# Other places and banks for norm turns, weight parts and bias rows, and the first batch's MLP directly behind the last attention averages

## Chip, cores and metric

One core of a Trainium2 chip runs the whole kernel. The time is the device time in microseconds: 1188.44 as the median of three runs (1187.24 to 1192.88).

## What is computed

```python
attn_in = _adaln(x, cond, ln1_w, ln1_b, g1_w, g1_b, b1_w, b1_b)      # x: 4 x 512 x 256
x = _attn(attn_in, attn_in, sa_wq, sa_wkv, sa_wo, sa_bo) + x         # 16 heads of 64, rotary q and k
cross_in = _adaln(x, cond, ln1_w, ln1_b, g1_w, g1_b, b1_w, b1_b)
ctx_n = _ln(context, ca_lnc_w, ca_lnc_b)                             # context: 4 x 512 x 192
x = _attn(cross_in, ctx_n, ca_wq, ca_wkv, ca_wo, ca_bo) + x
ffn_in = _adaln(x, cond, ln2_w, ln2_b, g2_w, g2_b, b2_w, b2_b)
h = jax.nn.gelu(ffn_in @ ff_w1 + ff_b1, approximate=False)           # 1024 wide
x = h @ ff_w2 + ff_b2 + x
```

All is in float32, and most products are sums of three matmuls over high and low parts of their factors.

## The kernel before

Attention runs as 64 periods, one for each pair of heads of one batch and layer (`PAIRS`). In a period TensorE makes the scores of pair p and the maxima's products of pair p + 1 by turns, then the averages of pair p, then projects queries and keys of a later pair, and in even and odd periods the output or the values. Norms are spread over periods: statistics on VectorE, rows on ScalarE, turning by TensorE transposes, scale and high part on ScalarE, low part on GpSimd. PSUM has eight banks (`ps`): scores take banks 0 to 3, the peaks' products 4 to 7, sums bank 0, averages bank 1, projections 3 to 6, turns bank 1 (6 for the last norm) and 7. Behind the last pair three more periods run, with the division, the last output projection and the norm of batch 2; then come four MLPs of eight blocks each, with the norm of batch 3 between the first two.

Of the kernel before, what the change touches and what calls it, by code (L numbers as in the profile page):

```python
# [10 lines left out]
NB = 4  # L11
# [27 lines left out]
def build(nc, x_d, ctx_d, pack_d, cond_d, ada_d, cols_d, ctxln_d, rows_d, w1_d, w2_d, rope_d, out_d):  # L39
    stack = ExitStack()  # L40
    with stack:
# [73 lines left out]
        sum_ps = ps[:, 0, :]  # L115
        o_ps = sum_ps
        av_ps = ps[:, 1, :]
        job_ps = (ps[:, 3, :], ps[:, 4, :])
        side_ps = (ps[:, 5, :], ps[:, 6, :])

        def ln_ps(n, r):
            return ps[:, (6 if n == LAST else 1, 7)[r], :]
# [88 lines left out]
        norm_at[norm_of(X, 2, 2)] = (PAIRS - 1, PAIRS, PAIRS + 1, False)  # L211
# [3 lines left out]
        low_in = {at[2] + 1: n for n, at in norm_at.items()}  # L215
# [42 lines left out]
        def norm_split(eng, n, r):  # L258
            kind, b, _ = order[n]
            rows = source(n)[1]  # L260
            high, low = (xn_hi, xn_lo) if kind == X else (ctx_hi, ctx_lo)
            eng.wait_ge(ln_scaled, 2 * n + r + 1)
            eng.tensor_tensor(low[0:rows, b, r, :], y[0:rows, r, :], high[0:rows, b, r, :], ALU.subtract)\
               .then_inc(ln_split, 1)

# [83 lines left out]
        def _(pool):  # L349
# [40 lines left out]
            def period(p):  # L390
                if p in low_in:
                    norm_split(pool, low_in[p], 0)
                    norm_split(pool, low_in[p], 1)
                if is_pair(p):
                    add_probs(p, 1)
                    add_probs(p, 2)
                n = stats_in.get(p)
                if n is not None and norm_at[n][3]:
                    refine_rstd(pool, n)
                if is_pair(p):  # L400
                    add_probs(p, 3)
                if n is not None and not norm_at[n][3]:
                    refine_rstd(pool, n)
                if is_job(p + 4):
                    rotate(p + 4)
                n = rows_in_period.get(p)
                if n is not None and order[n][0] == X:
                    add_bias(n)
# [3 lines left out]
            for p in range(FIRST, PAIRS + 3):  # L412
                period(p)
            add_bias(LAST)

        @block.scalar
        def _(act):
# [66 lines left out]
            def guess_inverse(g):  # L484
                act.wait_ge(summed, g + 1)
                if g > 0:
                    act.wait_ge(inverted, g)
                act.activation(inv[:, :], sum_ps, ACT.Ln).then_inc(logged, 1)
                act.wait_ge(logged, g + 1)
                act.activation(inv[:, :], inv[:, :], ACT.Exp, scale=-1.0).then_inc(guessed, 1)  # L490
# [13 lines left out]
            def high_o(g):  # L504
# [3 lines left out]
                act.copy(o_hi[:, g % 2, :], o_ps).then_inc(o_high, 1)  # L508
# [19 lines left out]
            def period(p):  # L528
# [6 lines left out]
                if is_pair(p + 2):  # L535
                    high_qk(p + 2)
                n = stats_in.get(p)
# [10 lines left out]
                keeps_v = p % 2 == 1 and is_quad(u + 1)  # L548
                for r in range(2):
                    if p in turned_in:  # L550
                        norm(turned_in[p], r)
                    if keeps_v:
                        keep_v(u + 1, r)
# [3 lines left out]
                if p in split_in:  # L557
                    split_weights(*split_in[p])
# [10 lines left out]
            act.copy(rope[:, :, :], ps[:, 1:3, :]).then_inc(rope_kept, 1)  # L569
# [10 lines left out]
            for p in range(FIRST, PAIRS + 3):  # L580
                period(p)

            def mlp(b):
                for f in range(FT):
                    act.wait_ge(hid_mm, 8 * b + f + 1)
                    if f >= 4:
                        act.wait_ge(hid_split, 8 * b + f - 3)
                    act.activation(hid[:, f % 4, :], ps[:, f % 4, :], ACT.Gelu,
                                   bias=cols[:, 8 * KT + f:8 * KT + f + 1]).then_inc(hid_ready, 1)

            guess_rstd(LAST)
            norm_rows(LAST)
            mlp(0)
            norm(LAST, 0)
            norm(LAST, 1)
            for b in range(1, NB):
                mlp(b)

        @block.tensor
        def _(pe):  # L600
# [10 lines left out]
            def turn_rope():  # L611
                pe.wait_ge(const_ready, 6)
                pe.wait_ge(rope_wide, 2)
                for s in range(2):
                    for tt in range(TT):
                        mm = pe.transpose(ps[:, 1 + s, tt * 128:(tt + 1) * 128],
# [8 lines left out]
            def norm(n, r):  # L625
                rows = source(n)[1]
                if r == 0:
                    pe.wait_ge(ln_rows, TT * (n + 1))
                    p = norm_at[n][2] if n in norm_at else -1
                    if p > 0:  # L630
                        pe.wait_ge(av_kept, min(p + 1, PAIRS))
# [40 lines left out]
            def project_out(u, r):  # L672
# [4 lines left out]
                if u == QUADS - 1:  # L677
                    pe.wait_ge(o_added, 2 * (u - 1) + r + 1)
                for t in range(2):
                    cut = slice((2 * r + t) * 128, (2 * r + t + 1) * 128)  # L680
                    for a in range(2):
                        c = slice(a * D, (a + 1) * D)
                        mm = parts(side_ps[r][:, t * D:(t + 1) * D], o_hi[:, a, cut], o_lo[:, a, cut],
# [10 lines left out]
            def score(g, kt):  # L694
                if kt == 0:
# [6 lines left out]
                    if g - 1 in turned_in:  # L702
                        pe.wait_ge(ln_scaled, 2 * turned_in[g - 1] + 1)
# [36 lines left out]
            def total(g):  # L740
# [3 lines left out]
                else:  # L744
                    pe.wait_ge(o_low, g)
                for h in range(2):
                    mm = pe.matmul(sum_ps[DH * h:DH * h + DH, :], ones[:, :], acc[:, g % 2, h, :], start=True, stop=True)  # L747
# [15 lines left out]
            def period(p):  # L763
# [11 lines left out]
                if is_pair(p + 1):  # L775
                    pe.wait_ge(maxed, 4 * (p + 1) + 4)
                if is_job(p + 4):
                    project(p + 4)
                n = turned_in.get(p)
                if n is not None:  # L780
                    norm(n, 0)
                    norm(n, 1)
# [9 lines left out]
            norm(0, 1)  # L792
            modulate(0)
            modulate(1)
            for p in range(FIRST, PAIRS + 3):
                period(p)

            def mlp(b):
                pe.wait_ge(ln_split, 2 * (norm_of(X, 2, 0) + b) + 2)

                def hidden(f):
                    if f >= 4:
                        pe.wait_ge(hid_ready, 8 * b + f - 3)
                    cut = slice(f * 128, (f + 1) * 128)
                    for kt in range(KT):
                        mm = parts(ps[:, f % 4, :], w1_hi[:, kt, cut], w1_lo[:, kt, cut],
# [15 lines left out]

                for f in range(3):
                    hidden(f)
                pe.wait_ge(ffw_split, 8)
                for f in range(FT):
# [14 lines left out]
        def _(dve):  # L841
# [46 lines left out]
            def split_weights(w, m):  # L888
                dve.wait_ge(w_high, 4 * w + m + 1)
                if m < 2:  # L890
                    for kt in range(KT):
                        c = slice(kt * D, (kt + 1) * D)
                        split = dve.tensor_tensor(w_lo[:, m, c].rearrange("p (e a f) -> p e a f", e=2, a=4),  # L893
                                                  w_raw[:, m, c].rearrange("p (a e f) -> p e a f", e=2, a=4),
                                                  w_hi[:, m, c].rearrange("p (e a f) -> p e a f", e=2, a=4),
                                                  ALU.subtract)
                    split.then_inc(w_split, 1)
                else:
                    dve.tensor_tensor(w_lo[:, m, :], w_raw[:, m, :], w_hi[:, m, :], ALU.subtract)\
                       .then_inc(w_split, 1)  # L900

# [6 lines left out]
            def normalise(g):  # L908
                dve.wait_ge(guessed, g + 1)
                dve.scalar_tensor_tensor(o_ps, sum_ps, -1.0, inv[:, :], ALU.mult, ALU.mult).then_inc(corrected, 1)  # L910
# [6 lines left out]
            def low_o(g):  # L917
                dve.wait_ge(o_high, g + 1)
                dve.tensor_tensor(o_lo[:, g % 2, :], o_ps, o_hi[:, g % 2, :], ALU.subtract).then_inc(o_low, 1)  # L919
# [15 lines left out]
            def add_out(u, r):  # L935
# [5 lines left out]
                dve.tensor_tensor(rows, side_ps[r].rearrange("p (t d) -> p t d", d=D), rows, ALU.add)\  # L941
# [10 lines left out]
            def period(p):  # L952
# [20 lines left out]
                if p in split_in:  # L973
                    split_weights(*split_in[p])
# [6 lines left out]
            split_weights(0, 0)  # L981
            split_weights(0, 1)
# [4 lines left out]
            split_weights(0, 2)  # L987
            split_weights(0, 3)
            for p in range(FIRST, PAIRS + 3):
                period(p)  # L990

            def mlp(b):
                for f in range(FT):
                    dve.wait_ge(hid_ready, 8 * b + f + 1)
                    if f >= 4:
                        dve.wait_ge(y_step, 8 * b + f - 3)
                    dve.tensor_copy(hid_hi[:, f % 4, :], hid[:, f % 4, :]).then_inc(hid_rounded, 1)
                    dve.wait_ge(hid_rounded, 8 * b + f + 1)
                    dve.tensor_tensor(hid_lo[:, f % 4, :], hid[:, f % 4, :], hid_hi[:, f % 4, :], ALU.subtract)\
                       .then_inc(hid_split, 1)  # L1000
# [85 lines left out]
```

## Time and profile before

| what | before |
|---|---|
| median of three runs | 1188.44 us |
| profiled execution's own time | 1189.7 us |
| its span | 1187.9 us |
| TensorE matmuls busy | 1109.8 us (93%) |
| VectorE busy | 873.6 us (74%) |
| ScalarE busy | 635.6 us (54%) |
| GpSimd busy | 717.4 us (60%) |
| mean granted clock of TensorE | 0.982 |

A part of the page gives 40 slices of the span, with the busy tenths of each engine and the clock that TensorE was granted:

```profile
PE   3589999999999999989999999999999999885998
DVE  1467887878788877877778877788788778755443
ACT  2346556565656555556765555555555555675321
POOL 1368677766676666578887666666666666773000
PEclk9789999999999999999999999999999999997999
```

PE is TensorE, DVE VectorE, ACT ScalarE, POOL GpSimd. Each slice is 29.7 us. A matmul's end is modelled, so neighbours overlap in the records. Averages over the span mix the attention periods with the short stretch between attention and MLP, which has to be read by itself.

### The profile page before, as it was taken

How to read it: one execution, taken by the hardware profiler on the slowest of the kernel's cores; microseconds unless marked ns; L12 is line 12 of the kernel's file. 1: busy time of each engine (PE TensorE's matmuls, PEld its weight loads, DVE VectorE, ACT ScalarE, POOL GpSimd, SP SyncE). 2: the span in 40 equal slices, each digit the busy share in tenths (PEclk: the TensorE clock that was granted, in tenths of full speed). 3: DMA queues.
4: the chain of work that ended last, by engine and by line, in shares of the span. 5: the costliest groups of instructions: out<-in, count | busy, mean ns of one | idle time of the engine just before them, and what ended most of it. 6: DMA issues, size and time to landing. Idle time of an engine off the chain costs nothing.

```text
span 1187.9 us, 18656 instructions
## 1 busy us (share of the span) xinstructions
PE 1109.8 (93%) x6888; PEld 787.2 (66%) x6888; DVE 873.6 (74%) x1068; ACT 635.6 (54%) x893; POOL 717.4 (60%) x454
## 2 busy tenths in 40 slices
PE   3589999999999999989999999999999999885998
PEld 3366666676666667666666666666666666564997
DVE  1467887878788877877778877788788778755443
ACT  2346556565656555556765555555555555675321
POOL 1368677766676666578887666666666666773000
PEclk9789999999999999999999999999999999997999
DMA  5112112221112111201112111211121112110001
GB/s 173 36 36 73 37 37 50 55 66 29 48 30 72 36 37 36 68 23 32 37 46 59 34 34 35 64 32 34 36 68 37 37 36 63 28 37 1 19 18 36
DMA packets 65689, 52.36 MB, mean 44 GB/s; under 512 B 29120, under 2 KB 48576, under 8 KB 65344
## 3 DMA queue, kind: packets, MB, share of 16 engines
q1 hardware_dynamic: 63712, 49.59, 16.7%
q10 hardware_dynamic: 1888, 1.59, 0.4%
q8 instruction: 55, 0.90, 0.3%
q14 instruction: 34, 0.28, 0.1%
HBM read 15.22 MB, written 2.10 MB: 15 GB/s over the span
## 4 chain that ended last, share of the span: by engine, by line
PE 79%; DVE 11%; ACT 4%; issue 4%; POOL 1%; DMA 1%; SPq 0%; ACTq 0%; POOLq 0%; DVEq 0%
PE ps L759 16%; PE ps L621 12%; PE ps L623 10%; PE ps L622 10%; PE ps L747 5%; PE ps L737 5%; PE ps L712 4%; DVE neg_max L906 4%; PE ps L819 4%; PE ps L718 4%; PE ps L714 4%; PE ps L716 3%; DVE w_lo L893 2%; PE ps L634 1%; ACT z L440 1%
## 5 line engine op out<-in xcount | busy, mean ns | idle before, releaser
L482 ACT ACTIVATE probs<-ps 128x1024 f32<-128x1024 f32 x256 | 262.0, 1026 | 211.4 <-PE ps L718 189.6
L906 DVE TENSOR_REDUCE neg_max<-ps 128x2 f32<-128x1024 f32 x256 | 299.1, 1219 | 56.9 <-PE ps L737 56.9
L371 POOL TENSOR_TENSOR acc<-acc,probs 128x1024 f32<-128x1024 f32 x128 | 308.4, 2409 | 18.4 <-ACT probs L482 0.4
L759 PE MATMUL ps<-probs,v 128*64 128x512 f32 x1024 | 230.7, 592 | 0.0
L379 POOL TENSOR_TENSOR eo<-tmp 128x512 f32<-128x512 f32 x64 | 92.4, 1443 | 210.8 <-DVE tmp L932 207.3
L366 POOL TENSOR_TENSOR acc<-probs 128x1024 f32<-128x1024 f32 x64 | 152.9, 2389 | 85.8 <-ACT probs L482 85.7
L759 PEld LDWEIGHTS ps<-probs,v 128*64 128x64 f32 x1024 | 73.6, 137 | 145.7 <-issue 145.7
L932 DVE TENSOR_TENSOR tmp<-ps,rope 128x1024 f32<-128x1024 f32 x128 | 150.5, 1214 | 6.7 <-PE ps L623 6.6
L621 PE MATMUL ps<-xn_hi,w_hi 128*128 128x512 f32 x256 | 110.1, 430 | 12.8 <-issue 6.4
L737 PE MATMUL ps<-hi 64*128 64x512 f32 x512 | 109.8, 419 | 11.2 <-DVE neg_max L906 8.5
L712 PE MATMUL ps<-max_rows,pick 64*128 64x512 f32 x512 | 109.5, 420 | 0.4 <-ACT probs L482 0.2
L623 PE MATMUL ps<-xn_hi,w_lo 128*128 128x512 f32 x256 | 104.4, 408 | 0.0
L622 PE MATMUL ps<-xn_lo,w_hi 128*128 128x512 f32 x256 | 104.2, 407 | 0.0
L718 PE MATMUL ps<-hi,lo 64*128 64x512 f32 x512 | 103.9, 395 | 0.0
L714 PE MATMUL ps<-hi 64*128 64x512 f32 x512 | 102.7, 392 | 0.0
L716 PE MATMUL ps<-lo,hi 64*128 64x512 f32 x512 | 102.1, 389 | 0.0
L737 PEld LDWEIGHTS ps<-hi 64*128 64x128 f32 x512 | 80.8, 306 | 32.1 <-DVE neg_max L906 21.5
L923 DVE TENSOR_TENSOR lo<-lo,hi 128x1024 fp32r<-128x1024 f32 x64 | 84.9, 1327 | 12.3 <-ACT hi L496 12.3
L621 PEld LDWEIGHTS ps<-xn_hi,w_hi 128*128 128x128 f32 x256 | 50.2, 196 | 58.8 <-issue 47.5
L621 PE MATMUL ps<-w_hi,o_hi 128*128 128x256 f32 x256 | 72.4, 283 | 12.0 <-DVE o_lo L919 9.0
L380 POOL TENSOR_TENSOR eo<-tmp 128x512 f32<-128x512 f32 x64 | 83.2, 1300 | 0.0
L919 DVE TENSOR_TENSOR o_lo<-ps,o_hi 128x512 fp32r<-128x512 f32 x64 | 44.3, 692 | 52.1 <-ACT o_hi L508 52.1
(109 smaller groups left out, 2182.6 us busy)
## 6 DMA issues: line engine op xcount, KB each, us to landing
lo<-eo SPq DMA_DIRECT2D x512, 64.0 KB, 2.0
w_raw<-pack_dram SPq DMA_DIRECT2D x16, 192.0 KB, 3.3
x<-x_dram SPq DMA_DIRECT2D x4, 512.0 KB, 10.5
w_raw<-pack_dram SPq DMA_DIRECT2D x8, 256.0 KB, 4.0
max_rows<-neg_max SPq DMA_DIRECT2D x128, 2.0 KB, 2.0
w_raw<-w_dram SPq DMA_DIRECT2D x2, 1024.0 KB, 5.8
out<-x SPq DMA_DIRECT2D x4, 512.0 KB, 2.9
ctx_in<-ctx_dram SPq DMA_DIRECT2D x4, 384.0 KB, 3.5
```

Source lines behind the costliest of these rows:

```text
L366: pool.tensor_tensor(acc[:, g % 2, :, :], probs[:, 0, :, :], probs[:, 1, :, :], ALU.add)\
L371: pool.tensor_tensor(acc[:, g % 2, :, :], acc[:, g % 2, :, :], probs[:, i, :, :], ALU.add).then_inc(added, 1)
L482: act.activation(probs[:, i, :, :], score_ps(i), ACT.Exp, scale=SCALE).then_inc(exped, 1)
L621: pe.matmul(out, a_hi, b_hi, start=first, stop=False)
L622: pe.matmul(out, a_hi, b_lo, start=False, stop=False)
L623: return pe.matmul(out, a_lo, b_hi, start=False, stop=last)
L712: pe.matmul(out[:, h, :], pick[half[h], :], max_rows[half[h], :], start=True, stop=False)
L718: mm = pe.matmul(out[:, h, :], k_lo[half[h], cut], q_hi[half[h], :], start=False, stop=True)
L737: mm = pe.matmul(out[:, h, :], hi[half, g % 2, 0, cut], hi[half, g % 2, 1, :], start=True, stop=True)
L759: mm = pe.matmul(av_ps[DH * h:DH * h + DH, :], v[:, u % 2, kt, c:c + DH], probs[:, kt, h, :], start=(kt == 0), stop=(kt == TT - 1))
L906: dve.tensor_reduce(neg_max[:, g % 2, :, i], peak_ps(i), AX.X, ALU.max, negate=True).then_inc(maxed, 1)
L932: dve.tensor_tensor(tmp[:, e, :, :], job_ps[e].unsqueeze(1).broadcast_to([128, 2, N]), rope[:, :, :], ALU.mult).then_inc(roped, 1)
```

## The change

Score, sum and turn banks: a norm turns into bank 2 (6 for the last two norms) and 7, not into bank 1 and 7, and doesn't wait for the kept averages; the sum of the last pair goes to bank 6, the last output projection to banks 7 and 6. Turns stand ahead of the projection of queries and keys, or, for norms made in a single period, between the two halves of the value projection. High weight parts are copied earlier in ScalarE's period; low weight parts are made by GpSimd, not VectorE, ahead of its rotation, and the bias rows are added there too, three periods after the statistics. The rotation table turns through banks 5 and 6, not 1 and 2. The three periods behind the last pair are gone: the first MLP starts behind the last averages, and the last sum, its division, the last output projection and the norms of batches 2 and 3 stand between blocks of the first two MLPs. `low_weights` is the old `split_weights` of VectorE with the engine as a parameter.

```diff
-        sum_ps = ps[:, 0, :]
-        o_ps = sum_ps
+
+        def sum_ps(g):
+            return ps[:, 6 if g == PAIRS - 1 else 0, :]
+
         av_ps = ps[:, 1, :]
         job_ps = (ps[:, 3, :], ps[:, 4, :])
         side_ps = (ps[:, 5, :], ps[:, 6, :])
+        last_ps = (ps[:, 7, :], ps[:, 6, :])
 
         def ln_ps(n, r):
-            return ps[:, (6 if n == LAST else 1, 7)[r], :]
+            return ps[:, (6 if n >= LAST - 1 else 2, 7)[r], :]
...
-        norm_at[norm_of(X, 2, 2)] = (PAIRS - 1, PAIRS, PAIRS + 1, False)
+        norm_at[norm_of(X, 2, 2)] = (PAIRS - 1, None, None, False)
         stats_in = {at[0]: n for n, at in norm_at.items()}
         rows_in_period = {at[1]: n for n, at in norm_at.items()}
         turned_in = {at[2]: n for n, at in norm_at.items()}
-        low_in = {at[2] + 1: n for n, at in norm_at.items()}
+        low_in = {at[2] + 1: n for n, at in norm_at.items() if at[2]}
+        bias_in = {at[0] + 3: n for n, at in norm_at.items() if at[1] is not None and order[n][0] == X}
 
...
+        def low_weights(eng, w, m):
+            eng.wait_ge(w_high, 4 * w + m + 1)
...
+                if p in split_in:
+                    low_weights(pool, *split_in[p])
+                if p in bias_in:
+                    add_bias(bias_in[p])
                 if is_job(p + 4):
                     rotate(p + 4)
-                n = rows_in_period.get(p)
-                if n is not None and order[n][0] == X:
-                    add_bias(n)
...
-            add_bias(LAST)
+            for n in (LAST - 2, LAST - 1, LAST):
+                norm_split(pool, n, 0)
+                norm_split(pool, n, 1)
+                add_bias(n)
...
                     guess_inverse(p - 1)
                 if is_pair(p + 2):
                     high_qk(p + 2)
+                if p in split_in:
+                    split_weights(*split_in[p])
                 n = stats_in.get(p)
                 at_once = n is not None and norm_at[n][3]
                 if at_once:
...
+                turned = turned_in.get(p)
+                turned_late = turned is not None and norm_at[turned][3]
+                if turned is not None and not turned_late:
+                    norm(turned, 0)
+                    norm(turned, 1)
+                if p % 2 == 1 and is_quad(u + 1):
+                    keep_v(u + 1, 0)
+                if turned_late:
+                    norm(turned, 0)
+                if p % 2 == 1 and is_quad(u + 1):
+                    keep_v(u + 1, 1)
+                if turned_late:
+                    norm(turned, 1)
...
-                if p in split_in:
-                    split_weights(*split_in[p])
...
+            def gelu(b, f):
+                act.wait_ge(hid_mm, 8 * b + f + 1)
+                if f >= 4:
+                    act.wait_ge(hid_split, 8 * b + f - 3)
+                act.activation(hid[:, f % 4, :], ps[:, (f + 3) % 4, :], ACT.Gelu,
+                               bias=cols[:, 8 * KT + f:8 * KT + f + 1]).then_inc(hid_ready, 1)
...
+            norm_rows(LAST - 1)
+            gelu(0, 0)
+            gelu(0, 1)
+            gelu(0, 2)
+            act.preload_act_table_set("natural_log_exp_and_others")
+            guess_inverse(PAIRS - 1)
+            gelu(0, 3)
+            high_o(PAIRS - 1)
+            gelu(0, 4)
+            gelu(0, 5)
+            norm(LAST - 1, 0)
+            norm(LAST - 1, 1)
+            gelu(0, 6)
+            gelu(0, 7)
+            act.preload_act_table_set("natural_log_exp_and_others")
             guess_rstd(LAST)
+            gelu(1, 0)
             norm_rows(LAST)
-            mlp(0)
+            for f in range(1, 5):
+                gelu(1, f)
             norm(LAST, 0)
             norm(LAST, 1)
-            for b in range(1, NB):
-                mlp(b)
+            for f in range(5, FT):
+                gelu(1, f)
+            for b in range(2, NB):
+                for f in range(FT):
+                    gelu(b, f)
...
                 if r == 0:
                     pe.wait_ge(ln_rows, TT * (n + 1))
-                    p = norm_at[n][2] if n in norm_at else -1
-                    if p > 0:
-                        pe.wait_ge(av_kept, min(p + 1, PAIRS))
                 out = ln_ps(n, r)
...
-                if u == QUADS - 1:
-                    pe.wait_ge(o_added, 2 * (u - 1) + r + 1)
+                out = last_ps[r] if u == QUADS - 1 else side_ps[r]
...
-                    if g - 1 in turned_in:
-                        pe.wait_ge(ln_scaled, 2 * turned_in[g - 1] + 1)
+                if kt == 1 and g - 1 in turned_in:
+                    pe.wait_ge(ln_scaled, 2 * turned_in[g - 1] + 1)
...
-                    pe.wait_ge(o_low, g)
+                    pe.wait_ge(o_added, 2 * (QUADS - 1))
                 for h in range(2):
-                    mm = pe.matmul(sum_ps[DH * h:DH * h + DH, :], ones[:, :], acc[:, g % 2, h, :], start=True, stop=True)
+                    mm = pe.matmul(sum_ps(g)[DH * h:DH * h + DH, :], ones[:, :], acc[:, g % 2, h, :], start=True, stop=True)
...
+                at_once = n is not None and norm_at[n][3]
+                if n is not None and not at_once:
+                    norm(n, 0)
+                    norm(n, 1)
                 if is_job(p + 4):
                     project(p + 4)
-                n = turned_in.get(p)
-                if n is not None:
-                    norm(n, 0)
-                    norm(n, 1)
                 if p % 2 == 0 and is_quad(u - 1):
                     project_out(u - 1, 0)
                     project_out(u - 1, 1)
                 if p % 2 == 1 and is_quad(u + 1):
                     project_v(u + 1, 0)
+                if at_once:
+                    norm(n, 0)
+                    norm(n, 1)
+                if p % 2 == 1 and is_quad(u + 1):
                     project_v(u + 1, 1)
 
             turn_rope()
             norm(0, 0)
...
+                    if b == 0 and f == 1:
+                        pe.wait_ge(o_low, PAIRS - 1)
+                    if b == 0 and f == 2:
+                        pe.wait_ge(av_kept, PAIRS)
+                        pe.wait_ge(ln_scaled, 2 * (LAST - 1))
...
+                def blocks(first, last):
+                    for f in range(first, last):
+                        if f + 3 < FT:
+                            hidden(f + 3)
+                        down(f)
+
                 for f in range(3):
                     hidden(f)
-                pe.wait_ge(ffw_split, 8)
-                for f in range(FT):
-                    if f + 3 < FT:
-                        hidden(f + 3)
-                    down(f)
+                if b == 0:
+                    total(PAIRS - 1)
+                    pe.wait_ge(ffw_split, 8)
+                    blocks(0, 3)
+                    project_out(QUADS - 1, 0)
+                    project_out(QUADS - 1, 1)
+                    blocks(3, 5)
+                    pe.wait_ge(o_added, 2 * QUADS)
+                    norm(LAST - 1, 0)
+                    norm(LAST - 1, 1)
+                    blocks(5, FT)
+                elif b == 1:
+                    blocks(0, 4)
+                    pe.wait_ge(ln_scaled, 2 * LAST)
+                    norm(LAST, 0)
+                    norm(LAST, 1)
+                    blocks(4, FT)
+                else:
+                    blocks(0, FT)
 
             pe.wait_ge(ffw_split, 4)
-            pe.wait_ge(o_added, 2 * QUADS)
-            pe.wait_ge(ln_scaled, 2 * LAST)
-            mlp(0)
-            norm(LAST, 0)
-            norm(LAST, 1)
-            for b in range(1, NB):
+            pe.wait_ge(o_added, 2 * (QUADS - 1))
+            for b in range(NB):
                 mlp(b)
...
-                if p in split_in:
-                    split_weights(*split_in[p])
...
+            for f in range(3):
+                split_hid(0, f)
+            normalise(PAIRS - 1)
+            split_hid(0, 3)
+            low_o(PAIRS - 1)
+            split_hid(0, 4)
+            add_out(QUADS - 1, 0)
+            add_out(QUADS - 1, 1)
+            split_hid(0, 5)
             norm_stats(LAST)
+            split_hid(0, 6)
+            split_hid(0, 7)
+            add_y(0)
             refine_rstd(dve, LAST)
-            mlp(0)
-            norm_split(dve, LAST, 0)
-            norm_split(dve, LAST, 1)
             for b in range(1, NB):
-                mlp(b)
+                for f in range(FT):
+                    split_hid(b, f)
+                add_y(b)
 
```

## Rows read from the trace of the kernel before

**Rows 1.** TensorE's waits between 100 and 1055 us: releaser, total, times, longest.

```profile
PE ps L634 <- ACT av L502: 9.7, 6, 2.4
PE ps L737 <- DVE neg_max L906: 6.9, 7, 2.2
```

**Rows 2.** Timeline behind the last averages: start, length, what, idle before and releaser.

```profile
1068.59 1.06 PE L634 MATMUL ps<-ident,z 128*128 128x128 f32 x8 [1.32 <-ACT av L502]
...
1079.65 0.58 PE L621 MATMUL ps<-w_hi,o_hi 128*128 128x256 f32 x1 [8.98 <-DVE o_lo L919]
...
1088.85 0.76 PE L621 MATMUL ps<-xn_hi,w_hi 128*128 128x512 f32 x1 [3.08 <-POOL xn_lo L263]
```

**Rows 3.** Chain of waits in the MLPs: start, length, what.

```profile
1091.74 0.43 PE ps L621
...
1115.27 0.23 PE ps L621
...
1120.88 1.43 PE ps L819 x12
```

More of the change, by code:

```diff
@@ L264, in norm_split @@
                .then_inc(ln_split, 1)
+        def low_weights(eng, w, m):
+            eng.wait_ge(w_high, 4 * w + m + 1)
+            if m < 2:
+                for kt in range(KT):
+                    c = slice(kt * D, (kt + 1) * D)
+                    split = eng.tensor_tensor(w_lo[:, m, c].rearrange("p (e a f) -> p e a f", e=2, a=4),
+                                              w_raw[:, m, c].rearrange("p (a e f) -> p e a f", e=2, a=4),
+                                              w_hi[:, m, c].rearrange("p (e a f) -> p e a f", e=2, a=4),
+                                              ALU.subtract)
+                split.then_inc(w_split, 1)
+            else:
+                eng.tensor_tensor(w_lo[:, m, :], w_raw[:, m, :], w_hi[:, m, :], ALU.subtract)\
+                   .then_inc(w_split, 1)
         block = stack.enter_context(nc.Block())
@@ L403, in period @@
                     refine_rstd(pool, n)
+                if p in split_in:
+                    low_weights(pool, *split_in[p])
+                if p in bias_in:
+                    add_bias(bias_in[p])
                 if is_job(p + 4):
                     rotate(p + 4)
-                n = rows_in_period.get(p)
-                if n is not None and order[n][0] == X:
-                    add_bias(n)
             pool.wait_ge(rows_in, 16)
             add_bias(0)
-            for p in range(FIRST, PAIRS + 3):
+            for p in range(FIRST, PAIRS):
                 period(p)
-            add_bias(LAST)
+            for n in (LAST - 2, LAST - 1, LAST):
+                norm_split(pool, n, 0)
+                norm_split(pool, n, 1)
+                add_bias(n)
         @block.scalar
@@ L487, in guess_inverse @@
                     act.wait_ge(inverted, g)
-                act.activation(inv[:, :], sum_ps, ACT.Ln).then_inc(logged, 1)
+                act.activation(inv[:, :], sum_ps(g), ACT.Ln).then_inc(logged, 1)
                 act.wait_ge(logged, g + 1)
@@ L507, in high_o @@
                     act.wait_ge(o_projected, 2 * (g // 2))
-                act.copy(o_hi[:, g % 2, :], o_ps).then_inc(o_high, 1)
+                act.copy(o_hi[:, g % 2, :], sum_ps(g)).then_inc(o_high, 1)
             def keep_v(u, r):
@@ L547, in period @@
                     guess_rstd(n)
[L548 to L553, printed above, removed]
+                turned = turned_in.get(p)
[11 more added lines that the diff above has]
+                    norm(turned, 1)
                 n = rows_in_period.get(p)
@@ L568, in _ @@
             act.wait_ge(rope_turned, 1)
-            act.copy(rope[:, :, :], ps[:, 1:3, :]).then_inc(rope_kept, 1)
+            act.copy(rope[:, :, :], ps[:, 5:7, :]).then_inc(rope_kept, 1)
             split_weights(0, 1)
@@ L579, in _ @@
             act.wait_ge(ada_step, 2 * ADA_STEPS)
-            for p in range(FIRST, PAIRS + 3):
+            for p in range(FIRST, PAIRS):
                 period(p)
-            def mlp(b):
-                for f in range(FT):
[L585 to L589, printed above, removed]
+            def gelu(b, f):
[19 more added lines that the diff above has]
+            act.preload_act_table_set("natural_log_exp_and_others")
             guess_rstd(LAST)
+            gelu(1, 0)
             norm_rows(LAST)
-            mlp(0)
+            for f in range(1, 5):
+                gelu(1, f)
             norm(LAST, 0)
             norm(LAST, 1)
-            for b in range(1, NB):
-                mlp(b)
+            for f in range(5, FT):
[3 more added lines that the diff above has]
+                    gelu(b, f)
         @block.tensor
@@ L615, in turn_rope @@
                     for tt in range(TT):
-                        mm = pe.transpose(ps[:, 1 + s, tt * 128:(tt + 1) * 128],
+                        mm = pe.transpose(ps[:, 5 + s, tt * 128:(tt + 1) * 128],
                                           eo[:, s, tt * 128:(tt + 1) * 128], ident[:, :])
@@ L682, in project_out @@
                         c = slice(a * D, (a + 1) * D)
-                        mm = parts(side_ps[r][:, t * D:(t + 1) * D], o_hi[:, a, cut], o_lo[:, a, cut],
+                        mm = parts(out[:, t * D:(t + 1) * D], o_hi[:, a, cut], o_lo[:, a, cut],
                                    w_hi[:, 3, c], w_lo[:, 3, c], a == 0, a == 1)
@@ L776, in period @@
                     pe.wait_ge(maxed, 4 * (p + 1) + 4)
+                n = turned_in.get(p)
+                at_once = n is not None and norm_at[n][3]
+                if n is not None and not at_once:
+                    norm(n, 0)
+                    norm(n, 1)
                 if is_job(p + 4):
                     project(p + 4)
-                n = turned_in.get(p)
-                if n is not None:
-                    norm(n, 0)
-                    norm(n, 1)
                 if p % 2 == 0 and is_quad(u - 1):
@@ L792, in _ @@
             norm(0, 1)
+            pe.wait_ge(rope_kept, 1)
             modulate(0)
             modulate(1)
-            for p in range(FIRST, PAIRS + 3):
+            for p in range(FIRST, PAIRS):
                 period(p)
@@ L803, in hidden @@
                         pe.wait_ge(hid_ready, 8 * b + f - 3)
+                    if b == 0 and f == 1:
[3 more added lines that the diff above has]
+                        pe.wait_ge(ln_scaled, 2 * (LAST - 1))
                     cut = slice(f * 128, (f + 1) * 128)
                     for kt in range(KT):
-                        mm = parts(ps[:, f % 4, :], w1_hi[:, kt, cut], w1_lo[:, kt, cut],
+                        mm = parts(ps[:, (f + 3) % 4, :], w1_hi[:, kt, cut], w1_lo[:, kt, cut],
                                    xn_hi[:, b, kt, :], xn_lo[:, b, kt, :], kt == 0, kt == KT - 1)
@@ L821, in down @@
                     mm.then_inc(y_step, 1)
+                def blocks(first, last):
[3 more added lines that the diff above has]
+                        down(f)
                 for f in range(3):
                     hidden(f)
-                pe.wait_ge(ffw_split, 8)
-                for f in range(FT):
-                    if f + 3 < FT:
-                        hidden(f + 3)
-                    down(f)
-            pe.wait_ge(ffw_split, 4)
-            pe.wait_ge(o_added, 2 * QUADS)
-            pe.wait_ge(ln_scaled, 2 * LAST)
-            mlp(0)
-            norm(LAST, 0)
-            norm(LAST, 1)
-            for b in range(1, NB):
+                if b == 0:
[15 more added lines that the diff above has]
+                    blocks(4, FT)
+                else:
+                    blocks(0, FT)
+            pe.wait_ge(ffw_split, 4)
+            pe.wait_ge(o_added, 2 * (QUADS - 1))
+            for b in range(NB):
                 mlp(b)
@@ L886, in norm_stats @@
                 dve.tensor_scalar(var_eps[:, :], mean_var[:, :, 1], EPS, None, ALU.add).then_inc(ln_step, 1)
[L888 to L900, printed above, removed]
             def peak(g, i):
@@ L909, in normalise @@
                 dve.wait_ge(guessed, g + 1)
-                dve.scalar_tensor_tensor(o_ps, sum_ps, -1.0, inv[:, :], ALU.mult, ALU.mult).then_inc(corrected, 1)
+                o_ps = sum_ps(g)
+                dve.scalar_tensor_tensor(o_ps, o_ps, -1.0, inv[:, :], ALU.mult, ALU.mult).then_inc(corrected, 1)
                 dve.wait_ge(corrected, g + 1)
@@ L918, in low_o @@
                 dve.wait_ge(o_high, g + 1)
-                dve.tensor_tensor(o_lo[:, g % 2, :], o_ps, o_hi[:, g % 2, :], ALU.subtract).then_inc(o_low, 1)
+                dve.tensor_tensor(o_lo[:, g % 2, :], sum_ps(g), o_hi[:, g % 2, :], ALU.subtract).then_inc(o_low, 1)
             def low_qk(g):
@@ L940, in add_out @@
                 rows = x[:, b, 2 * r:2 * r + 2, :]
-                dve.tensor_tensor(rows, side_ps[r].rearrange("p (t d) -> p t d", d=D), rows, ALU.add)\
+                out = last_ps[r] if u == QUADS - 1 else side_ps[r]
+                dve.tensor_tensor(rows, out.rearrange("p (t d) -> p t d", d=D), rows, ALU.add)\
                    .then_inc(o_added, 1)
@@ L980, in _ @@
             refine_rstd(dve, 0)
-            split_weights(0, 0)
-            split_weights(0, 1)
+            low_weights(dve, 0, 0)
+            low_weights(dve, 0, 1)
             modulate(0)
@@ L986, in _, with split_hid, add_y @@
             modulate(1)
-            split_weights(0, 2)
-            split_weights(0, 3)
-            for p in range(FIRST, PAIRS + 3):
+            low_weights(dve, 0, 2)
+            low_weights(dve, 0, 3)
+            for p in range(FIRST, PAIRS):
                 period(p)
[L992 to L1000, printed above, removed]
+            def split_hid(b, f):
+                dve.wait_ge(hid_ready, 8 * b + f + 1)
+                if f >= 4:
+                    dve.wait_ge(y_step, 8 * b + f - 3)
+                dve.tensor_copy(hid_hi[:, f % 4, :], hid[:, f % 4, :]).then_inc(hid_rounded, 1)
+                dve.wait_ge(hid_rounded, 8 * b + f + 1)
+                dve.tensor_tensor(hid_lo[:, f % 4, :], hid[:, f % 4, :], hid_hi[:, f % 4, :], ALU.subtract)\
+                   .then_inc(hid_split, 1)
+            def add_y(b):
                 dve.wait_ge(biased, 2 * NB + b + 1)
```

## The prediction

> TensorE bounds the kernel in the attention part: between 100 and 1055 us its listed waits for others are few. Six waits of norm turns for the kept averages cost 9.7 us, seven waits of peak matmuls for VectorE's maxima 6.9 us [rows 1]. The turns' new bank 2 needs no kept averages, so most of the 9.7 us goes. Moving the low weight parts to GpSimd takes work out of VectorE ahead of the maxima; I expect about a third of the 6.9 us back. GpSimd has slack, since it mostly waits for VectorE ahead of its rotations. Together about 9 us, less 1 us for waits that turn up elsewhere: 8 us.
>
> The end of attention is a serial chain. TensorE's averages end near 1067.3; it waits 1.32 us for the last-but-two norm's turn, 8.98 us for the last averages' division and split, and 3.08 us for the next norm's low part [rows 2]: 13.4 us beside some gaps, 21.5 us in all up to the MLP at 1088.85. Now the first batch's MLP starts right behind the averages and the chain runs beneath it. It also starts at the lower clock: a 512-column matmul takes 0.43 us there, 0.23 later [rows 3].
>
> What is given back: TensorE can do four hidden blocks, about 6 to 9 us, and then waits for ScalarE, which has the norm of batch 1, the w2 copies, the rows of batch 2 and a table change ahead of its first Gelu: some 3 us. The norms of batches 2 and 3 now stand between Gelus: two stalls of TensorE of 2 to 3.5 us, about 5 together. The output projection (2.8 us at full clock, 5.1 here), and the turns remain. Of the 21.5 us, 7 of work remain, 3 and 5 are lost again, leaving 6 to 8 us. Sum: 1188.4 - 8 - 7 = 1173 us.
>
> The strongest way to the other side: Gelus, table changes, norms and the division in one ScalarE order starve TensorE by 8 us more in each of the first two MLPs while the clock falls, and the late weight splits on GpSimd delay rotations by 6 us; then 1195 us.
>
> Predicted: 1173 us, range 1163 to 1183; faster by over 0.5% 0.88, within 0.5% 0.07, slower 0.05.

## The result and the profile after

The changed kernel takes 1169.34 us (median of four runs, 1169.1 to 1171.3) against 1188.65 us for the kernel before in the same comparison (1187.24 to 1192.88): a ratio of 0.983, interval 0.980 to 0.985, or 19.3 us less. Its profiled execution has a span of 1167.3 us.

The 40 slices of the page after, in the same order as before:

```profile
PE   3589999999999999999999999999999999987898
DVE  2578787878788777877888777777777878756443
ACT  3346556565656555566675555555555555676311
POOL 1368787777777776688888777777777676672200
PEclk9789999999999999999999999999999999999989
```

GpSimd's busy time rose from 717.4 to 778.6 us, VectorE's fell from 873.6 to 854.2. The dip of TensorE between attention and MLP (`885998` at the end of its row before) has become a shallower, longer one (`987898`).

TensorE's waits between 100 and 1055 us, which answer to [rows 1] (releaser, total, times, longest):

```profile
PE ps L782 <- DVE x L1001: 5.3, 5, 1.5
PE ps L670 <- issue: 3.0, 2, 1.5
PE ps L757 <- ACT probs L504: 1.2, 6, 0.2
```

The waits for kept averages and, in this stretch, those for maxima are gone. Waits of peak matmuls for VectorE's sum of the output (`x`) are new.

The timeline of the change, TensorE's rows that answer to [rows 2]:

```profile
1050.53 0.47 PE L670 MATMUL ps<-xn_hi,w_hi 128*128 128x512 f32 x1 [0.52 <-ACT xn_hi L476]
1056.48 0.50 PE L670 MATMUL ps<-xn_hi,w_hi 128*128 128x512 f32 x1 [3.31 <-DVE w_lo L1009]
1081.83 0.58 PE L875 MATMUL ps<-w_hi,hid_hi 128*128 128x256 f32 x1 [5.82 <-DVE hid_lo L1056]
1110.15 0.58 PE L875 MATMUL ps<-w_hi,hid_hi 128*128 128x256 f32 x1 [4.42 <-DVE hid_lo L1056]
```

Before, TensorE waited 1.32 + 8.98 + 3.08 = 13.4 us in the end of the kernel [rows 2]; now it waits 0.52 + 3.31 + 5.82 + 4.42 = 14.1 us there. The clock, which answers to [rows 3], in the chain of waits of the change:

```profile
1081.83 4.69 PE ps L875 x24
...
1087.21 0.24 PE ps L670
...
1092.11 1.44 PE ps L875 x12
...
1110.15 7.18 PE ps L875 x36
```

24 down matmuls right behind the stall of 5.8 us take 0.195 us each on average, later ones 0.12: the granted clock is 0.66 from 1081.8 to 1087.0 us. It is 0.59 from 1110.1 to 1117.4 us, behind the stall of 4.4 us, but 1.00 from 1056.0 to 1064.0 us, behind that of 3.3. Against 0.12 us each the two groups lose 1.8 and 2.9 us, 4.7 in all. Before, 24 matmuls of the last output projection took 5.1 us instead of 2.9, and the first 15 of the MLP 6.0 instead of 3.5, again 4.7 us in all. The first MLP's start at half clock [rows 3] is gone, but the loss to the clock has only moved behind the two long stalls.

Where the 20.6 us between the two spans come from is read best from one instruction that every period has, the sum of a pair over its keys. The sum of pair 62, right ahead of the last averages, starts here in the kernel before and after (timeline, TensorE):

```profile
1062.77 0.65 PE L747 MATMUL ps<-acc,ones 128*64 128x512 f32 x2 [0.27 <-ACT probs L482]
```

```profile
1041.69 0.65 PE L792 MATMUL ps<-acc,ones 128*64 128x512 f32 x2 [0.29 <-ACT probs L504]
```

It comes 21.1 us earlier. From there to the end of the span the kernel before needs 1187.9 - 1062.8 = 125.1 us and the changed one 1167.3 - 1041.7 = 125.6. In the traces the gain lies in attention, and the new end brings nothing. The table gives the time from sum to sum, in us, for both and for the experiments below. Pairs 11 to 18 and 19 to 26 hold the context norms' last turns and plain periods, 27 to 34 the norms of cross-attention.

| kernel | start to sum 10 | 10 to 18 | 18 to 26 | 26 to 34 | 34 to 42 | 42 to 62 | 62 to end |
|---|---|---|---|---|---|---|---|
| before | 248.8 | 126.3 | 124.9 | 135.6 | 122.5 | 304.6 | 125.1 |
| change | 246.2 | 122.5 | 121.6 | 132.1 | 120.6 | 298.7 | 125.6 |
| attention's changes, old end | 246.2 | 122.5 | 121.8 | 132.1 | 121.0 | 299.2 | 130.0 |
| weight parts alone | 245.4 | 122.5 | 122.1 | 134.3 | 121.0 | 300.2 | 125.8 |
| turns alone | 249.3 | 130.8 | 128.9 | 136.1 | 122.6 | 302.2 | 124.4 |
| low parts early on VectorE | 246.2 | 122.9 | 122.1 | 140.4 | 121.2 | 300.3 | 125.9 |
| late bias additions | 244.8 | 122.5 | 121.6 | 132.1 | 120.5 | 298.8 | 120.4 |
| Gelus first | 245.5 | 122.5 | 121.9 | 132.2 | 120.6 | 298.6 | 114.1 |

### The profile page after: what moved, and what is told of

It is laid out like the page before. It is cut to its first block, busy times and chain, and to the rows that moved or that the text cites. A ratio compares the mean times of both kernels' runs of the same rounds, so it can differ in the third digit from the quotient of the medians.

```text
span 1167.3 us, 18656 instructions
## 1 busy us (share of the span) xinstructions
PE 1102.5 (94%) x6888; PEld 790.5 (68%) x6888; DVE 854.2 (73%) x1024; ACT 640.0 (55%) x897; POOL 778.6 (67%) x498
## 4 chain that ended last, share of the span: by engine, by line
PE 82%; DVE 7%; ACT 5%; issue 3%; DMA 1%; SPq 1%; POOL 1%; ACTq 0%; DVEq 0%; POOLq 0%
PE ps L804 16%; PE ps L670 11%; PE ps L672 10%; PE ps L671 10%; PE ps L757 6%; PE ps L792 5%; PE ps L782 5%; PE ps L763 5%; PE ps L759 5%; PE ps L761 5%; PE ps L875 4%; DVE tmp L991 1%; ACT xn_hi L476 1%; SPq L325 1%; DVE lo L982 1%
## 5 line engine op out<-in xcount | busy, mean ns | idle before, releaser
L964 DVE TENSOR_REDUCE neg_max<-ps 128x2 f32<-128x1024 f32 x256 | 303.0, 1226 | 83.7 <-PE ps L782 82.9
L397 POOL TENSOR_TENSOR eo<-tmp 128x512 f32<-128x512 f32 x64 | 92.6, 1447 | 144.9 <-DVE tmp L991 141.5
L982 DVE TENSOR_TENSOR lo<-lo,hi 128x1024 fp32r<-128x1024 f32 x64 | 95.6, 1494 | 12.3 <-ACT hi L518 12.3
L969 DVE SCALAR_TENSOR_TENSOR ps<-ps,inv 128x512 f32<-128x512 f32 x64 | 44.6, 697 | 57.1 <-ACT inv L512 57.1
L536 ACT COPY v<-ps 128x512 f32<-128x512 f32 x64 | 37.5, 588 | 89.2 <-PE ps L672 89.1
```

The costliest lines, as they stand in the source:

```text
L964: dve.tensor_reduce(neg_max[:, g % 2, :, i], peak_ps(i), AX.X, ALU.max, negate=True).then_inc(maxed, 1)
```

## What held TensorE before, in one period

The timeline of the kernel before around 692 us, VectorE, GpSimd and TensorE (a period in which a weight part is split):

```profile
691.37 1.29 POOL L379 TENSOR_TENSOR eo<-tmp 128x512 f32<-128x512 f32 x1 [3.43 <-DVE tmp L932]
692.61 1.29 POOL L380 TENSOR_TENSOR eo<-tmp 128x512 f32<-128x512 f32 x1
...
692.74 1.72 DVE L899 TENSOR_TENSOR w_lo<-w_raw,w_hi 128x512 fp32r<-128x512 f32 x1
...
695.15 0.39 PE L718 MATMUL ps<-hi,lo 64*128 64x512 f32 x2
695.65 0.62 PE L737 MATMUL ps<-hi 64*128 64x512 f32 x2
```

The low part takes 1.72 us, though the same form takes 0.69 elsewhere. It meets GpSimd's addition, which ends at 692.61 + 1.29 = 693.90, and ends 0.56 us behind it. Only then can VectorE take the maxima of the next pair, the third peak matmul pair waits for them, and TensorE's pairs, 0.23 us apart elsewhere, show a step of 0.50 here. The row has no bracket: a wait this short isn't in the list of waits. But the period takes 15.5 us, and the neighbours without a split 15.0 to 15.1.

Here the high part was ready in time. For 14 of the 28 low parts it wasn't: VectorE stood idle 1.1 to 3.5 us until ScalarE's copy was made, as at 739.09 us (VectorE's waits of the kernel before, 100 to 1035 us; then its timeline):

```profile
DVE w_lo L893 <- ACT w_hi L471: 17.7, 7, 3.5
DVE w_lo L899 <- ACT w_hi L475: 12.8, 7, 2.1
```

```profile
739.09 1.02 DVE L899 TENSOR_TENSOR w_lo<-w_raw,w_hi 128x512 fp32r<-128x512 f32 x1 [2.14 <-ACT w_hi L475]
```

That period takes 15.5 us too. So a low part could end late for two reasons, GpSimd's addition beside it and ScalarE's late copy ahead of it, and the change takes away both.

The place of the first rows, around 692 us before, looks like this after the change (timeline, GpSimd and VectorE):

```profile
673.67 2.29 POOL L281 TENSOR_TENSOR w_lo<-w_raw,w_hi 128x512 fp32r<-128x512 f32 x1
677.14 1.29 POOL L397 TENSOR_TENSOR eo<-tmp 128x512 f32<-128x512 f32 x1 [1.18 <-DVE tmp L991]
...
679.20 1.23 DVE L964 TENSOR_REDUCE neg_max<-ps 128x2 f32<-128x1024 f32 x1 [0.66 <-PE ps L782]
```

GpSimd makes the part in time in which it waited for VectorE's rotation products, and is free again when these come. VectorE now waits for the peak matmul, not the reverse.

## Experiments

### The attention changes with the old end

All changes of attention, with the three periods behind the last pair and the four MLPs as before.

```diff
 # the kernel before, with
+    low weight parts on GpSimd, high parts early on ScalarE
+    norm turns in bank 2, new order, no wait for av_kept
+    bias_in = {at[0] + 3: n for n, at in norm_at.items() if order[n][0] == X}
 # and unchanged:
     for p in range(FIRST, PAIRS + 3):
         period(p)
```

> The attention part's changes (weight parts, norm turns and their bank, bias rows) with the end of the kernel before. My theory from the two traces: the last pair's first averages begin 21.1 us earlier after the change (1041.7 against 1062.8 us), and from there to the end both kernels need the same (125.6 and 125.1 us), so the whole gain lies in attention: 1167 to 1170 us, no slower than the full change by more than 1 us. Rival (the prediction's split): attention brings 8 us and the new end 7 to 10 us, so this kernel takes 1177 to 1181 us.

Measured: 1172.71 us against 1189.92, ratio 0.9845 (0.9817 to 0.9874). The interval overlaps that of the full change, so the runs give the new end at most a few us, and the rival's 1177 to 1181 is out. But the time is also above the theory's 1167 to 1170. The trace shows why: sum 62 starts at 1042.7, but the old end takes 130.0 us here, not 125.1. The bias addition now meets the low parts of `w2`, the second MLP weight. VectorE's row for these four, and the wait of the last output projection:

```profile
1051.91 5.44 DVE L975 TENSOR_TENSOR w_lo<-w_raw,w_hi 128x512 fp32r<-128x512 f32 x4 [3.31 <-ACT w_hi L542]
```

```profile
1060.83 0.58 PE L644 MATMUL ps<-w_hi,o_hi 128*128 128x256 f32 x1 [11.01 <-DVE o_lo L945]
```

The four took 3.16 us before, and the wait was 8.98 us [rows 2]. A wait of 2.7 us for the first MLP's low part (`hid_lo`) is new as well. Ahead of it a step of the last norm's statistics on VectorE takes 2.31 us instead of 0.16 beside another bias addition; that this makes the wait isn't shown. So next to its own attention the new end is worth some 4 us in the trace; next to the kernel before, nothing.

### The weight parts alone

```diff
@@ ScalarE's period
                     high_qk(p + 2)
+                if p in split_in:
+                    split_weights(*split_in[p])
@@ GpSimd's period
+                if p in split_in:
+                    low_weights(pool, *split_in[p])
                 if is_job(p + 4):
                     rotate(p + 4)
@@ VectorE's period, behind add_out
-                if p in split_in:
-                    split_weights(*split_in[p])
```

> The kernel before with one part of the change: low weight parts on GpSimd ahead of its rotation, high parts copied earlier on ScalarE. Theory A: each of the 28 low parts made by VectorE held back the next period's maxima and so TensorE by some 0.3 to 0.5 us; without them 28 x 0.4 = 11 us go: about 1177 us (1174 to 1180). Rival (the prediction): only a third of the 6.9 us listed as waits for maxima comes back: 1186 us.

Measured: 1174.29 us against 1189.92, ratio 0.9861 (0.9833 to 0.9889): 15.6 us less by the medians, 16.5 by the ratio. Its waits between 100 and 1055 us:

```profile
PE ps L650 <- ACT av L518: 12.2, 7, 2.4
PE ps L637 <- issue: 3.0, 2, 1.5
```

No wait for maxima is left. The seven waits for kept averages are all still there (over the whole span 12.2 us against 11.1 before), yet the kernel is as fast as with all of attention's changes. Theory A holds, and its 11 us were too low: periods in which a norm and a weight part meet lose more than 0.4 us (the period up to sum 11 takes 17.9 us before and 16.0 here). Period by period, 19 get shorter by 0.3 to 0.5 us, 7.6 us in all, and of these the list of waits before shows a single 0.15 us. The six that hold the other listed waits for maxima, 6.8 us, get shorter by 9.9 us in all. One period without a weight part gets shorter by 1.5 us, and a few in the stretch from 26 to 34 get longer. The edit moves ScalarE's copies as well as the low parts, and no run moves the copies alone.

### The turns alone

```diff
-            return ps[:, (6 if n == LAST else 1, 7)[r], :]
+            return ps[:, (6 if n == LAST else 2, 7)[r], :]
@@ TensorE's norm
-                    p = norm_at[n][2] if n in norm_at else -1
-                    if p > 0:
-                        pe.wait_ge(av_kept, min(p + 1, PAIRS))
@@ and the new order of turns on TensorE and ScalarE, and the table's banks
```

> The kernel before with the other part: norm turns in bank 2 without the wait for the kept averages, ahead of the projections or between the value projections, rotation table in banks 5 and 6; weights and bias rows as before. Theory A: the waits for the kept averages (9.7 us) mostly go, 7 to 9 us in all: 1179 to 1182 us. Rival: the turns only move, and their bank now holds back the next scores: 1185 us or more.

Measured: 1194.0 us against 1189.92, ratio 1.0033 (1.0020 to 1.0045): on the rival's side, and slower than before. The waits for kept averages are gone, and larger ones for maxima stand in their place (waits, 100 to 1075 us; then timelines of TensorE, VectorE and GpSimd at the largest):

```profile
PE ps L741 <- DVE neg_max L916: 13.0, 6, 4.0
```

```profile
267.98 0.81 PE L741 MATMUL ps<-hi 64*128 64x512 f32 x2 [4.03 <-DVE neg_max L916]
...
261.76 5.03 DVE L903 TENSOR_TENSOR w_lo<-w_raw,w_hi 128x256 fp32r<-128x256 f32 x2 [2.85 <-ACT w_hi L471]
...
261.49 2.72 POOL L263 TENSOR_TENSOR ctx_lo<-z,ctx_hi 96x512 fp32r<-96x512 f32 x2
264.17 2.34 POOL L366 TENSOR_TENSOR acc<-probs 128x1024 f32<-128x1024 f32 x1
```

Two low parts on VectorE take 5.03 us (2.1 us in the kernel before at this place, behind a wait of 3.46 us for ScalarE's copy, 2.85 here). They end at 266.79, 0.28 us behind GpSimd's addition. The turns come earlier, and TensorE reaches the peaks while VectorE is still held. The rival's reason, the turn's bank, isn't it: no wait of scores for the norm's scale is listed. With the low parts off VectorE the same turns shorten the time to sum 62 by 1045.6 - 1042.7 = 2.9 us (that run had the bias rows moved too); this is a trace against a trace, and the two medians, 1172.7 and 1174.3, don't tell them apart.

### Low parts early, still on VectorE

```diff
@@ VectorE's period
+                if p in split_in:
+                    split_weights(*split_in[p])
                 if is_job(p + 4):
                     rotate(p + 4, 0)
                     rotate(p + 4, 1)
@@ behind add_out
-                if p in split_in:
-                    split_weights(*split_in[p])
@@ ScalarE's high parts early, as in the run with the weight parts alone
```

> The kernel before with the weight parts moved in time alone: high parts copied earlier on ScalarE, low parts still on VectorE but ahead of its rotation products, not behind them and the output's sums, so no longer directly ahead of the next maxima. Theory 1 (the place in VectorE's order counts, and the engine doesn't): nearly as fast as with the parts on GpSimd, 1173 to 1177 us. Theory 2 (VectorE's time itself counts, 43 us of low parts, and what is put ahead of the rotation only pushes it and all behind it): 1182 to 1189 us.

Measured: 1182.2 us against 1189.24, ratio 0.9938 (0.9917 to 0.9960): 7 us less, at the lower edge of the second theory's range. But the table tells more. From sum 10 on, in every stretch but 26 to 34, this kernel is within 0.4 us of the one with the parts on GpSimd (18 to 26: 122.1 in both). So VectorE can do this work in those stretches without loss. In the kernel before the parts took 43.3 us of its time (23.6 + 19.7 between 80 and 1035 us); here most take 0.7 to 0.8 us each, as GpSimd isn't rotating beside them and ScalarE's copy is ready. In 26 to 34 it needs 140.4 against 134.3. There GpSimd's additions run late and hold VectorE (VectorE, GpSimd and TensorE of this kernel):

```profile
514.89 2.80 DVE L923 TENSOR_TENSOR lo<-lo,hi 128x1024 fp32r<-128x1024 f32 x1
517.61 2.95 DVE L893 TENSOR_TENSOR w_lo<-w_raw,w_hi 128x256 fp32r<-128x256 f32 x2
...
514.19 5.75 POOL L371 TENSOR_TENSOR acc<-acc,probs 128x1024 f32<-128x1024 f32 x2
...
523.57 0.63 PE L737 MATMUL ps<-hi 64*128 64x512 f32 x2 [3.18 <-DVE x L941]
```

So both theories hold, each in its stretches: in plain periods the earlier place with the earlier copy is enough, and the engine matters where norms make GpSimd late. How much of the first the copy alone would give isn't shown.

### Late bias additions

```diff
-            for n in (LAST - 2, LAST - 1, LAST):
-                norm_split(pool, n, 0)
-                norm_split(pool, n, 1)
-                add_bias(n)
+            norm_split(pool, LAST - 2, 0)
+            norm_split(pool, LAST - 2, 1)
+            pool.wait_ge(ffw_split, 8)
+            add_bias(LAST - 2)
+            for n in (LAST - 1, LAST):
+                norm_split(pool, n, 0)
+                norm_split(pool, n, 1)
+            for n, step in ((LAST - 1, 8 * 2 + 2), (LAST, 8 * 3 + 2)):
+                pool.wait_ge(y_step, step)
+                add_bias(n)
```

> The full change, with the last three bias additions of GpSimd moved: the first behind the last w2 low part, the others into the third and fourth MLP. In the trace of the change VectorE's hid_lo takes 2.7 instead of 0.7 us when it meets such an addition, and the four w2 low parts 5.5 instead of 3.2 us. Theory B (VectorE is held by GpSimd): the waits of 3.3, 5.8 and 4.4 us in the first two MLPs shrink by about 2 us each: 4 to 6 us less than the full change, 1163.5 to 1165.5 us. Rival (ScalarE's order, the norms' four activations between Gelus, sets these waits): no change, 1168.5 to 1170 us.

Measured: 1162.34 us against 1189.92, ratio 0.9764 (0.9733 to 0.9795), clear of the change's interval. From sum 62 on it needs 120.4 us, 5.2 less than the change; 1.4 us more were gained ahead of it, where its edit does nothing, so only the 5.2 count, and the median lies 1.2 us below theory B's range. The first fence is the timeline of VectorE and GpSimd in the change, the second that of VectorE with late bias additions:

```profile
1079.07 2.71 DVE L1056 TENSOR_TENSOR hid_lo<-hid,hid_hi 128x512 fp32r<-128x512 f32 x1
...
1078.70 2.52 POOL L404 TENSOR_TENSOR x<-x,bias_rows 128x1024 f32<-128x1024 f32 x1
```

```profile
1079.13 0.69 DVE L1062 TENSOR_TENSOR hid_lo<-hid,hid_hi 128x512 fp32r<-128x512 f32 x1
```

TensorE's waits from 1040 us on, late bias additions:

```profile
PE ps L881 <- DVE hid_lo L1062: 8.0, 3, 3.8
PE ps L676 <- DVE w_lo L1015: 1.1, 1, 1.1
```

The waits of 5.8 and 4.4 us become 3.8 and 2.4, and that of 3.3 becomes 1.1, with a new one of 1.8 ahead of the first down matmuls.

### Gelus ahead of the norms' scale

```diff
-            norm(LAST - 1, 0)
-            norm(LAST - 1, 1)
             gelu(0, 6)
             gelu(0, 7)
+            norm(LAST - 1, 0)
+            norm(LAST - 1, 1)
...
-            for f in range(1, 5):
+            for f in range(1, 7):
                 gelu(1, f)
             norm(LAST, 0)
             norm(LAST, 1)
-            for f in range(5, FT):
+            for f in range(7, FT):
                 gelu(1, f)
```

> The full change with one thing moved in ScalarE's order: Gelus 6 and 7 of the first MLP stand ahead of the four scale activations of batch 2's norm, and Gelus 5 and 6 of the second ahead of those of batch 3's. Theory (the order starves TensorE): the waits of 5.8 us and 4.4 us of down matmuls for hid_lo go nearly altogether, with some lower-clock matmuls behind them: 9 to 12 us less than the full change, 1157 to 1161 us. Rival (GpSimd's bias additions alone set these waits): 0 to 4 us less, since VectorE is still held by them: 1165 to 1169 us.

Measured: 1157.89 us against 1189.24, ratio 0.9731 (0.9713 to 0.9749). From sum 62 to the end 114.1 us, 11.5 less than the change. Its waits from 1040 us on:

```profile
PE ps L670 <- DVE w_lo L1009: 3.3, 1, 3.3
PE ps L875 <- DVE hid_lo L1056: 1.6, 1, 1.6
PE ps L670 <- ACT xn_hi L476: 0.5, 1, 0.5
```

Of the two stalls of the down matmuls in the middle of the MLPs (10.2 us in the change) 1.6 us are left, and the granted clock is 0.99 from 1060 to 1110 us. Behind the 1.6 us stands a low part held by a bias addition:

```profile
1100.87 2.75 DVE L1056 TENSOR_TENSOR hid_lo<-hid,hid_hi 128x512 fp32r<-128x512 f32 x1
```

The theory holds: ScalarE's order makes these stalls, and GpSimd's hold adds some 2 us to each. Both edits together weren't run.

## Why the forecast hit the time and missed both of its terms

The forecast was 1173 us, as 8 us from attention and 7 us from the new end; measured were 1169.3. The sum was near by luck, because its two large errors went opposite ways.

**The main cause of the gain was under-sized.** The change gains 21.1 us in attention and, in the traces, nothing behind it: the sum of pair 62 starts at 1041.7 instead of 1062.8 us, and the rest takes 125.6 instead of 125.1 us. Most of it comes from the weight parts. With the low parts alone made on GpSimd, and ScalarE's high copies earlier, the kernel took 1174.3 us against 1189.9, 16.5 us less by the ratio. Before, the low parts stood on VectorE right ahead of the next pair's maxima, for which TensorE waits, and they ended late. 14 of the 28 waited 1.1 to 3.5 us for ScalarE's copy of the high part. Those of 128x512 took 1.4 us on average instead of 0.69, as GpSimd's rotation ran at the same time. The forecast took the direction right, but expected back a third of the 6.9 us listed as waits for maxima, 2.3 us. The failed step was to price it from the list of waits. With the weight parts moved, the six periods that hold 6.8 us of these waits got shorter by 9.9 us in all. Another 19 periods got shorter by 0.3 to 0.5 us each, 7.6 us in all, where the list shows a single 0.15 us. These delays are seen in the length of periods, 15.5 us with a split and 15.0 to 15.1 without.

**Engine or place.** With the low parts kept on VectorE but put ahead of its rotation products, and ScalarE's copies earlier as well, the kernel took 1182.2 us against 1189.2. In the plain periods it was as fast as with them on GpSimd (122.1 us for eight in both, 124.9 before), and slower where cross-attention's norms come (140.4 against 134.3 us), since GpSimd's additions held VectorE there. So in plain periods the engine isn't the cause, but the order: the place of the low part, the copy that it needs, or both, which no run separates. The engine matters where GpSimd runs late.

**The turns' bank was priced as a gain of its own, and isn't one.** The forecast let most of 9.7 us of waits for the kept averages go. These waits did go, but with turns and banks changed alone the kernel took 1194.0 us against 1189.9, slower by 0.33% (0.20 to 0.45). Two low parts on VectorE then ran into GpSimd's work and took 5.03 us, and TensorE waited 4.03 us for maxima instead. A removed wait was lost to the next one in line. Beside the moved low parts the same turns shorten attention by 2.9 us in the traces, which the medians don't resolve.

**The new end was over-sized.** It was forecast that of 21.5 us between the last averages and the MLP 7 would be work, 3 lost at the start and 5 in two stalls, which leaves some 7 us of gain. The stalls came, one at the start and two behind norms, but measured 3.3, 5.8 and 4.4 us, with 0.5 for ScalarE's scaling of a norm: 14.1 us of waits where the forecast had 8, against 13.4 before. The first ended with VectorE's low parts of the second MLP weight, not with a Gelu as forecast. One missed term is contention of VectorE with GpSimd. The low part of a hidden block took 2.71 us instead of 0.69, and the four low parts of the second MLP weight 5.5 instead of 3.2, when a bias addition of GpSimd ran. With these additions moved away the end needed 120.4 instead of 125.6 us and the kernel 1162.3 us. The larger part is order: with two Gelus ahead of the norm's four scale activations in each of the first two MLPs the end needed 114.1 us and the kernel 1157.9.

**What held, and the clock.** GpSimd had room for the low parts, since it waited for VectorE's rotation products. The clock behind the stalls had no term in the forecast's sum, and it made no difference between the kernels: 24 down matmuls behind the wait of 5.8 us took 4.69 us and 36 behind that of 4.4 us 7.18, where 12 at full clock took 1.44. That is 4.7 us lost, as much as before in the last output projection and at the MLP's start. Behind the wait of 3.3 us the clock stayed at full speed. The forecast gave 1 us for waits that turn up elsewhere; the list of the change shows 5.3 us for VectorE's output sums, most of it in periods where a norm is done.

What isn't settled: ScalarE's earlier copies weren't run alone, and neither was the bias rows' share in attention. With all of attention's changes and the old end, that end took 130.0 instead of 125.1 us, with the low parts of the second MLP weight at 5.44 instead of 3.16 us beside a bias addition; the rest of these 5 us wasn't taken apart.

## What to carry to other kernels

Compare the length of like periods, with and without the operation in question, before you price a wait by the list of waits: many delays of half a microsecond can make more than the waits that are listed. When work leaves the path of an engine, ask what stood right ahead of the operation that the busiest engine waits for and what it waited for itself, and try the other place on the same engine before another engine. When a serial chain is laid under other work, put the work that the busiest engine needs next ahead of the chain's on every engine, and keep GpSimd's large additions away from VectorE's short ones.

## What the runs showed of the hardware

VectorE's element-wise operations with both inputs in SBUF were held while GpSimd ran one of its own. This was seen in four places: `w_lo` at 692.74 ended 0.56 us behind GpSimd's addition (1.72 us in all); `hid_lo` at 1079.07 ended at 1081.78, 0.56 us behind the bias addition (2.71 us); the second `hid_lo` did the same around 1107 us; and two `w_lo` of 128x256 took 5.03 us, ending 0.28 us behind GpSimd. Without GpSimd beside them the 128x512 form took 0.69 us and the 128x256 form 0.41. It isn't a slowing in proportion: the end follows GpSimd's by a step that goes with the operation's own size. The maxima, read from PSUM, took 1.21 to 1.23 us in both kernels, with GpSimd's additions beside them or not, and the subtraction `o_lo`, with one input in PSUM, 0.69 us in all 64 cases.

The Trainium skill, in "SBUF — State Buffer", section "Who interferes with whom", says that a VectorE instruction with two SBUF inputs contends with a GpSimd instruction that reads SBUF, and that issue order decides which of the two is blocked. The traces agree in the first three cases: GpSimd's operation started first, and VectorE's ended 0.56 us behind it. In the fourth the second `w_lo` started at 262.98 us beside a GpSimd operation that ended at 264.21. It stayed held through GpSimd's next one too, which started at 264.17 and ended at 266.51. So a VectorE operation was held by one that started behind it, and there the measurement goes beyond issue order.

The Trainium skill also says there that casts can contend for the ports that VectorE and GpSimd share. The traces agree: the cast `hid_hi` at 1078.02 took 1.01 us beside a GpSimd subtraction that ran from 1077.48 to 1078.74, and 0.41 us at 1081.70 with GpSimd done.

The price of a low part differs by engine: 128x512 took 0.69 us on VectorE undisturbed, and on GpSimd in the change either 1.28 to 1.30 us or 2.27 to 2.31, 2.00 on average; the one at 673.67 us, which took 2.29, ran beside a VectorE subtraction with both inputs in SBUF. GpSimd was still as good a place in plain periods (122.1 us for eight in both) and the better one where cross-attention's norms come (134.3 against 140.4 us): the busiest engine's path decides, not the cost of the operation.
